# Norm and router logits of a transformer layer on eight cores, with statistics ahead and the tokens stationary

**Profile.** One profiled execution on the slowest core, in us unless ns is written; L12 is line 12 of the kernel. 1 busy time (PEld: TensorE's weight loads), 2 busy tenths in 40 slices (PEclk: granted clock), 3 DMA queues, 4 the chain that ended last, 5 costly groups with the idle time before them and its releaser, 6 DMA issues.

```text
span 6500.4 us, 67542 instructions; the slowest of 8 cores (6413.4 to 6500.4 us)
## 1 busy us (share of the span) xinstructions
PE 3901.4 (60%) x24797; PEld 2168.3 (33%) x25075; DVE 1321.9 (20%) x2717; ACT 1000.7 (15%) x2353; POOL 1070.5 (16%) x1095
## 2 busy tenths in 40 slices
PE   3441455544547488867988555555555555555589
PEld 1110333433435233323333333333333333333333
DVE  2222111111101111122111222222222222222234
ACT  2220000000000011110111221122222122222211
POOL 0003444444445310111111000000000000000000
PEclk9999777777667677877777566566666666666678
DMA  1056667676674544554445111111111111110233
GB/s 46 33 178 160 137 145 135 144 145 126 138 154 90 136 64 64 60 123 72 56 65 73 10 10 10 10 10 10 10 10 10 10 10 10 10 10 1 52 123 142
DMA packets 394030, 456.76 MB, mean 70 GB/s; under 512 B 313792, under 2 KB 314096, under 8 KB 377328
## 3 DMA queue, kind: packets, MB, share of 16 engines
q0 software_dynamic: 361024, 285.53, 28.0%
q1 hardware_dynamic: 32688, 166.90, 7.4%
HBM read 1091.21 MB, written 115.87 MB: 186 GB/s over the span
## 4 chain that ended last, share of the span: by engine, by line
PE 48%; DMA 14%; issue 11%; DVE 11%; POOL 8%; ACT 5%; DVEq 1%; another core or an unknown queue 0%; ACTq 0%; POOLq 0%; SPq 0%
PE psC L540 8%; DMA wk_sb<-w_down,wrow 7%; PE psE L595 4%; PE psD L588 4%; POOL wk_sb L325 4%; PE psC L610 4%; PE psA L557 4%; PE psB L557 4%; POOL wk_sb L319 4%; PE psA L526 3%; DVE wk_sb L957 3%; ACT wk_sb L697 3%; PE psB L526 3%; DVE wk_sb L949 3%; DMA wk_sb<-sh_up 3%
## 5 line engine op out<-in xcount | busy, mean ns | idle before, releaser
L588 PE MATMUL psD<-ident_b,wk_sb 128*128 128x128 bf16 x2176 | 298.4, 307 | 775.8 <-DVE wk_sb L949 775.8
L509 PE MATMUL psC<-wk_sb,big_sb 128*128 128x512 bf16 x1457 | 401.0, 444 | 320.3 <-DMA wk_sb<-w_down,wrow 315.2
L540 PE MATMUL psC<-wk_sb 128*128 128x512 bf16 x2006 | 528.8, 432 | 17.8 <-ACT wk_sb L669 14.4
L588 PEld LDWEIGHTS psD<-ident_b,wk_sb 128*128 128x128 bf16 x2176 | 218.4, 139 | 928.0 <-issue 928.0
L595 PE MATMUL psE<-wk_sb 128*128 128x128 bf16 x2176 | 292.7, 304 | 362.1 <-DVE wk_sb L957 362.1
L526 PE MATMUL psA<-xn_sb,wk_sb 128*128 128x512 bf16 x1004 | 288.2, 448 | 285.4 <-DMA wk_sb<-sh_up 283.5
L319 POOL DMA_INDIRECT wk_sb<-w_up,wrow x376 | 374.0, 995 | 504.4 <-PE psB L498 359.5
L498 PE MATMUL psA<-big_sb,wk_sb 128*128 128x128 bf16 x3008 | 226.0, 250 | 382.0 <-DMA wk_sb<-w_up,wrow 382.0
L375 POOL DMA_DIRECT2D wk_sb<-Wqkv x96 | 84.1, 907 | 2243.8 <-PE psB L566 2158.1
L325 POOL DMA_INDIRECT wk_sb<-w_down,wrow x376 | 378.6, 1007 | 315.6 <-PE psC L509 204.2
L697 ACT ACTIVATE wk_sb<-psC 128x512 f32<-128x512 f32 (+3 forms) x640 | 335.1, 532 | 281.2 <-DVE psC L941 255.8
(11 more groups left out here) (159 smaller groups left out, 4225.4 us busy)
## 6 DMA issues: line engine op xcount, KB each, us to landing
y_scr<-big_sb SPq DMA_DIRECT2D x47, 1024.0 KB
wk_sb<-x SPq DMA_DIRECT2D x32, 1024.0 KB, 6.9
wk_sb<-sh_up POOLq DMA_DIRECT2D x128, 256.0 KB, 5.2
wk_sb<-sh_down POOLq DMA_DIRECT2D x16, 2048.0 KB, 24.9
wk_sb<-Wqkv POOLq DMA_DIRECT2D x96, 256.0 KB, 7.1
xg_scr<-wk_sb SPq DMA_DIRECT2D x47, 512.0 KB, 16.7
big_sb<-xg_scr SPq DMA_DIRECT2D x47, 512.0 KB
out<-wk_sb SPq DMA_DIRECT2D x16, 1024.0 KB, 4.9
```

The costliest lines, as they stand in the source:

```text
L509: mm = t.matmul(psC[:, c * 512:c * 512 + 512], aj[j % 2][:, ii, :], jdn[:, ii, c * 512:c * 512 + 512], start=(ii == 0), stop=(ii == 7))
L540: mm = t.matmul(psC[:, c0:c0 + 512], Ae[:, ii, tt * 128:tt * 128 + 128], wdn[:, ii, c0:c0 + 512], start=(ii == 0), stop=(ii == 7))
L588: mm = t.transpose(psD[:, i * 128:i * 128 + 128], A_sb[:, r * 128:r * 128 + 128], ident_b)
```

**Starting point.**

| | us |
|---|---|
| median of three runs | 6544.48 |
| all three runs | 6544.48, 6465.65, 6735.35 |
| profiled execution, time of the slowest core | 6501.91 |
| profiled execution, span of core 0 | 6500.4 |
| busy: TensorE matmul, VectorE, ScalarE, GpSimd | 3901.4, 1321.9, 1000.7, 1070.5 |
| mean granted TensorE clock, by die | 0.724 and 0.761 |

**Task.**

```python
xn = _layernorm(x, axis=-1)
s = attention(xn, Wqkv, bqkv, Wo, bo)            # 16 heads of 128
logits = jnp.einsum('th,eh->te', xn, router_weight)
scores = jax.nn.sigmoid(logits)                  # top 2 of 16, by groups of 4
routed = sum over the two chosen experts of  w_e * relu2(xn @ w_up[e]) @ w_down[e]
shared = relu2(xn @ shared_up) @ shared_down
g = silu(routed + shared)
x = x + s * g
```

**Patch.** The router weights and the q/k/v biases arrive already laid out as the core needs them, so their transposes on the core are gone. The statistics come from `bn_stats` and `bn_aggr` on VectorE two tiles ahead, and the norm itself on ScalarE is issued one tile ahead; `x` has four buffers instead of two. The transposes come in batches of four blocks of one tile, each batch filling a PSUM bank; ScalarE copies the bank out in f32, and VectorE casts that copy to bf16. The logit matmuls follow two batches later, with the tokens stationary (128 x 128) and the router weights moving (16 columns), straight into the layout the router wants; the copies and transposes of the logits are gone.

```diff
-        xbuf = [wk(0, [128, DM], F32), wk(8192, [128, DM], F32)]
...
+        xbuf = [wk(i * 8192, [128, DM], F32) for i in range(4)]
+        xt32 = [wk(o, [128, 4, 128], F32) for o in (49152, 51200, 57344, 59392)]
...
@@ sync
-            for ht in range(NT):
-                if ht >= 2:
-                    s.wait_ge(rw_t, ht - 1)
-                s.dma_start(rst[:, ht % 2, :], rw_d[:, ht * 128:(ht + 1) * 128]).then_inc(rw_in[ht % 2], 16)
+            s.dma_start(rwT.rearrange("p a b -> p (a b)"), rw_d).then_inc(rw_in, 16)
+            s.dma_start(bq_cols, bqkv_d).then_inc(bias_in, 16)
             for tt in range(NT):
-                if tt >= 2:
-                    s.wait_ge(xn_done, tt - 1)
-                s.dma_start(xbuf[tt % 2], x_d[tt * 128:(tt + 1) * 128, :]).then_inc(x_in[tt % 2], 16)
+                if tt >= 4:
+                    s.wait_ge(xn_done, tt - 3)
+                s.dma_start(xbuf[tt % 4], x_d[tt * 128:(tt + 1) * 128, :]).then_inc(x_in[tt % 4], 16)
             s.wait_ge(consts, 15)
             for j in range(NJ):
                 s.dma_start(xg_d[j * 128:(j + 1) * 128, :], zero).then_inc(zeroed, 16)
@@ tensor
-                    t.transpose(pc[:, 0:128], xnb[0][:, ht * 128:(ht + 1) * 128], ident_f)
-                    t.transpose(pc[:, 128:256], xnb[1][:, ht * 128:(ht + 1) * 128], ident_f).then_inc(xt_psum, 1)
-                    t.wait_ge(xt_f, gi + 1)
...
-                    t.matmul(psA[0:16, 0:256], rwT[:, ht, :], xt32[ht % 2],
-                             start=(ht == 0), stop=(ht == NT - 1)).then_inc(lgt_mm, 1)
+            def turn_x(q):
+
+                tt, b = divmod(q, 4)
+                if b == 0:
+                    t.wait_ge(xn_done, tt + 1)
+                if q >= 4:
+                    t.wait_ge(xt_f, q - 3)
+                for i in range(4):
+                    h0 = (b * 4 + i) * 128
+                    mm = t.transpose(psC[:, b * 512 + i * 128:b * 512 + i * 128 + 128], xnb[tt % 2][:, h0:h0 + 128],
+                                     ident_f)
+                mm.then_inc(xt_psum, 1)
+
+            def logit(q):
+                tt, b = divmod(q, 4)
+                t.wait_ge(xt_f, q + 1)
+                for i in range(4):
+                    ht = b * 4 + i
+                    mm = t.matmul(psA[:, tt * NE:tt * NE + NE], xt32[b][:, i, :], rwT[:, ht, :],
+                                  start=(ht == 0), stop=(ht == NT - 1))
+                mm.then_inc(lgt_mm, 1)
+
+            for q in range(4 * NT):
+                turn_x(q)
+                if q >= 2:
+                    logit(q - 2)
@@ scalar
+            def normed(tt):
...
+                a.activation(rs, va, AF.Ln).then_inc(act_own, 1)
...
+                a.activation(rs, rs, AF.Exp, scale=-0.5).then_inc(act_own, 1)
...
+                a.activation(nb, nm, AF.Identity, scale=rs).then_inc(act_own, 1)
...
+                a.activation(xnb[tt % 2], xbuf[tt % 4], AF.Identity, bias=nb, scale=rs).then_inc(xn_done, 1)
+
+            normed(0)
+            for tt in range(NT):
+                if tt + 1 < NT:
+                    normed(tt + 1)
+                for b in range(4):
+                    q = tt * 4 + b
+                    a.wait_ge(xt_psum, q + 1)
+                    if q >= 4:
+                        a.wait_ge(lgt_mm, q - 3)
+                        a.wait_ge(xt_bf, q - 3)
+                    a.activation(xt32[b].rearrange("p a b -> p (a b)"), psC[:, b * 512:b * 512 + 512],
                                  AF.Identity).then_inc(xt_f, 1)
@@ vector
+            def stats(tt):
...
+                for c in range(4):
+                    chained(v.bn_stats(bs[:, c * 6:c * 6 + 6], xbuf[tt % 4][:, c * 512:c * 512 + 512]))
+                settle()
+                chained(v.bn_aggr(mv, bs.rearrange("p (a b) -> p a b", b=6)))
...
+            stats(0)
+            stats(1)
+            for tt in range(NT):
+                if tt + 2 < NT:
+                    stats(tt + 2)
+                for b in range(4):
+                    v.wait_ge(xt_f, tt * 4 + b + 1)
+                    v.tensor_copy(xn_sb[:, b * 4:b * 4 + 4, tt * 128:tt * 128 + 128], xt32[b]).then_inc(xt_bf, 1)
```

More of the change, by code:

```diff
@@ L41, in build_program @@
     wqkv_d = nc.dram_tensor("Wqkv", [DM, 3 * DM], F32, kind="ExternalInput").ap()
-    bqkv_d = nc.dram_tensor("bqkv", [3 * DM], F32, kind="ExternalInput").ap()
+    bqkv_d = nc.dram_tensor("bqkv", [128, 48], F32, kind="ExternalInput").ap()
     wo_d = nc.dram_tensor("Wo", [DM, DM], F32, kind="ExternalInput").ap()
     bo_d = nc.dram_tensor("bo", [DM], F32, kind="ExternalInput").ap()
-    rw_d = nc.dram_tensor("rw", [NE, DM], F32, kind="ExternalInput").ap()
+    rw_d = nc.dram_tensor("rw", [128, NT * NE], F32, kind="ExternalInput").ap()
     ebias_d = nc.dram_tensor("e_bias", [NE], F32, kind="ExternalInput").ap()
@@ L79, in build_program @@
         wrow = sb("wrow", [128, NJ, 8], I32)
[L80 to L83, removed]
         st = sb("stats", [128, 32], F32)
+        bst = sb("bst", [128, 2, 24], F32)
         psA = ps("psA", [128, 512], F32)
@@ L105, in wk @@
             return a
-        xbuf = [wk(0, [128, DM], F32), wk(8192, [128, DM], F32)]
-        xnb = [wk(16384, [128, DM], F32), wk(24576, [128, DM], F32)]
-        dump = [wk(32768, [128, DM], F32), wk(43008, [128, DM], F32)]
-        xt32 = [wk(40960, [128, 256], F32), wk(41984, [128, 256], F32)]
+        xbuf = [wk(i * 8192, [128, DM], F32) for i in range(4)]
+        xnb = [wk(32768, [128, DM], F32), wk(40960, [128, DM], F32)]
+        xt32 = [wk(o, [128, 4, 128], F32) for o in (49152, 51200, 57344, 59392)]
         zero = wk(67584, [128, DM], BF16)
@@ L179, in build_program @@
         bias_in = sem("bias_in")
-        rw_in = [sem("rw_in0"), sem("rw_in1")]
-        bias_t = sem("bias_t")
+        rw_in = sem("rw_in")
         bias_ok = sem("bias_ok")
-        rw_t = sem("rw_t")
-        rw_ok = sem("rw_ok")
-        x_in = [sem("x_in0"), sem("x_in1")]
+        x_in = [sem(f"x_in{i}") for i in range(4)]
         dve_own = sem("dve_own")
         act_own = sem("act_own")
-        sq_done = sem("sq_done")
         var_done = sem("var_done")
         rstd_done = sem("rstd_done")
-        nbias_done = sem("nbias_done")
         xn_done = sem("xn_done")
@@ L197, in build_program @@
         lgt_mm = sem("lgt_mm")
-        lgt_row = sem("lgt_row")
-        lgt_t = sem("lgt_t")
-        lgt_ok = sem("lgt_ok")
         sig_done = sem("sig_done")
@@ L390, in _ @@
                         ).then_inc(ebias_in, 16)
-            s.dma_start(bstage, bqkv_d.rearrange("(a b) -> a b", b=128)).then_inc(bias_in, 16)
-            for ht in range(NT):
-                if ht >= 2:
-                    s.wait_ge(rw_t, ht - 1)
-                s.dma_start(rst[:, ht % 2, :], rw_d[:, ht * 128:(ht + 1) * 128]).then_inc(rw_in[ht % 2], 16)
+            s.dma_start(rwT.rearrange("p a b -> p (a b)"), rw_d).then_inc(rw_in, 16)
+            s.dma_start(bq_cols, bqkv_d).then_inc(bias_in, 16)
             for tt in range(NT):
-                if tt >= 2:
-                    s.wait_ge(xn_done, tt - 1)
-                s.dma_start(xbuf[tt % 2], x_d[tt * 128:(tt + 1) * 128, :]).then_inc(x_in[tt % 2], 16)
+                if tt >= 4:
+                    s.wait_ge(xn_done, tt - 3)
+                s.dma_start(xbuf[tt % 4], x_d[tt * 128:(tt + 1) * 128, :]).then_inc(x_in[tt % 4], 16)
             s.wait_ge(consts, 15)
@@ L437, in _ @@
             t.wait_ge(consts, 15)
[L438 to L455, removed]
-                    t.transpose(pc[:, 0:128], xnb[0][:, ht * 128:(ht + 1) * 128], ident_f)
-                    t.transpose(pc[:, 128:256], xnb[1][:, ht * 128:(ht + 1) * 128], ident_f).then_inc(xt_psum, 1)
-                    t.wait_ge(xt_f, gi + 1)
-                    if ht == 0 and tp:
-                        t.wait_ge(lgt_row, 2 * tp)
-                    t.matmul(psA[0:16, 0:256], rwT[:, ht, :], xt32[ht % 2],
-                             start=(ht == 0), stop=(ht == NT - 1)).then_inc(lgt_mm, 1)
[L463 to L468, removed]
@@ L469, in _ @@
-            t.wait_ge(lgt_ok, NT)
+            t.wait_ge(rw_in, 16)
+            def turn_x(q):
[9 more added lines that the diff above has]
+                mm.then_inc(xt_psum, 1)
@@ L470, in _ @@
+            logit(4 * NT - 2)
+            logit(4 * NT - 1)
             t.wait_ge(mask_ok, 1)
@@ L474, in _ @@
             t.wait_ge(slots_ok, 1)
-            t.wait_ge(xt_bf, 128)
-            t.wait_ge(xt_f, 128)
+            t.wait_ge(xt_bf, 4 * NT)
+            t.wait_ge(bias_ok, 1)
+            t.wait_ge(bias_in, 16)
             def gather_t(j):
@@ L615, in _ @@
         def _(a):
[L616 to L638, removed]
@@ new lines, in normed @@
+            def normed(tt):
+                o = tt % 2 * 6
+                va, nm, rs, nb = (st[:, o + i:o + i + 1] for i in range(2, 6))
+                a.wait_ge(var_done, tt + 1)
+                a.activation(rs, va, AF.Ln).then_inc(act_own, 1)
```

(39 more changed lines are left out.)

**Predicted.** It took a round trip between engines to bound the first 516 us, and TensorE afterwards. A gain of about 275 us, the rest unchanged, from the 6544 us median and profiled 6500 us gave 6255 us, range 6170 to 6340.

**Outcome.** Run time went down by 5.2%.

The changed kernel ran in 6255.74 us (median of 4 runs, 6138.15 to 6414.67) against 6526.24 us (median of 4, 6465.65 to 6735.35). The ratio is 0.948, with a 95% interval of 0.937 to 0.959; the ratio leaves out the runs in which one die (four of the eight cores) fell behind the other and the medians do not, which is why the medians alone give a smaller gain. 5.2% of 6526 us is 339 us, with the interval 267 to 412 us.

What follows compares the result with a forecast made beforehand.

Steps and rivals of the forecast that it cites:

- The bound before: First 516 us: a round trip bounds the loop, 128 steps of 2.84 us in strict order, 364 us.
- What bounds the loop afterwards: Changed first-stage loop: TensorE should bound it, at most about 14 us per tile; ScalarE (ACT) keeps up.
- The size of a tile: Changed first-stage loop, per 128 tokens: transposes 6.7 us plus logits 7.2 us, at most about 14 us, likely 13.
- The tie with the zeroed scratch: Before the scatter: 24.6 MB of zero writes end near 260 to 270 us, as routing does; may cost 10 us.
- The rest moves up unchanged: Everything from the scatter on starts about 275 us earlier and otherwise stays the same.
- The way to the slower side: After the light first stage: granted clock a tenth lower adds 310 us, end near 6580 us; slower outcome's chance 0.02.

**Why the prediction was right.**

**The bound before.** The prediction said that no engine bound the first stage but a round trip, 128 steps of 2.84 us in strict order, with the norms of a pair on top. The runs bear this out, and it is the main cause of the gain: TensorE stood for 298 of the 516 us ahead of the sigmoid and stands for 19 of 177 now, which is 279 of the 339 us that this stage became shorter. With the logits put back right behind their transposes the sigmoid came 83 us later, with statistics and norms put back behind the tile before it 103 us later, with both 166 us, with both and handoffs of two blocks in place of four 225 us. The same smaller handoffs by themselves, with the lag kept, cost 9 us. The other 114 us were not undone in a run of their own: by the traces some 60 are TensorE standing for the bf16 copy ahead of the f32 copy, 21 are the start of the loop, which was that much later, and the rest is open.

**What bounds the loop afterwards.** It said that TensorE would, and that ScalarE would keep up. TensorE is busy for 153 of 154 us of the loop, and the logits wait for ScalarE's copies for 0.7 us in all.

**The size of a tile: the term that was off.** It took 13 us a tile, from 0.42 us for a transpose and twice 0.22 us for the weights of a logit "when nothing overlaps", and a loop that ends near 230 us. A tile takes 9.81 us, four batches of 2.453, and the sigmoid starts at 176.8 us. The sixteen transposes, priced at 6.7 us, take 3.7 (0.93 us for four), and the sixteen logits, priced at 7.2, take 6.1 (1.52 us for four). The 0.42 us is what one transpose lasts; four back to back take 1.09 us from the first start to the last end, since the next one starts 0.22 us later; in the kernel before, the two transposes of a step already started 0.27 us apart (225.94 and 226.21 us). A mean duration was read as the distance between starts. This made the forecast of the scatter 260 us where it was 208, and the gain 275 us where it was 339: 53 of these 64 us are the loop, and most of the rest is the wait for the scratch that did not come.

**The tie with the zeroed scratch.** It expected the writes of zeros to be issued from near 180 us, to end near 260 to 270 us, at about the same time as the router, and to cost up to 10 us of waiting. The last load of `x` went out at 116.9 us, the writes were issued from 117.4 to 178.3 us, and the DMA traffic ended near 192 us, so the scatter at 208.4 us waited for no transfer. The mechanism exists: when the logits in the other orientation brought the router 52 us forward, the scatter did wait for these writes, 7 us on the slowest core.

**The rest moves up unchanged.** The program behind the scatter does, its time only roughly. On one and the same core the expert, shared and attention stretches took 1660, 1240 and 2645 us before and 1670, 1235 and 2665 us after, but the output projection took 231.5 us at a granted clock of 0.98 before and 278 us at 0.80 after; on another core the shared experts became 171 us shorter, at 0.88 instead of 0.76. From slowest core to slowest core the scatter moved by 339 us and the end by 317.

**The way to the slower side** was a granted clock a tenth lower behind a shorter light stage, 310 us. It did not come: over the whole span the two dies (four cores each) had 0.724 and 0.761 before and 0.737 and 0.735 after, and single stages went either way, as above. Its premise, that the clock is 1.0 in the first stage and falls after it, does not hold either: the 1.00 there has no record of the clock behind it, and the weight loads of that stage, 0.18 to 0.22 us each, last as long as those at the lower level, where at the upper one such a load took 0.105 us.

**Why 6255 us and 6256 us agree so closely.** That is luck. The forecast took 275 us off a figure between 6500 and 6544 us, the first stage gave 339, 64 us more, and the four runs of the changed kernel lie between 6138 and 6415 us, far wider than the match. The range held; the term to learn from is the 53 us by which the loop ended sooner.

**What the prediction did not see.** It priced the logits with the tokens stationary, 7.2 us a tile, and did not weigh them against the other orientation. Taken by itself this part of the change costs time: with the router weights stationary, as before, and everything else as changed, the sigmoid starts at 125.0 us, not 176.8, and the scatter, after its wait for the zeros, at 163.7, not 208.4. The kernel's whole time (6105 us, one run) is too close to the changed kernel's lowest, 6138 us, to add to that.

**What to carry to other kernels.**

Where every engine is below half busy in a stage, look for one item that goes round several engines before the next is issued, and let the second use of it follow two items later: the lag alone was worth 83 us here, and with lag and norms ahead half the batch cost only 9 us. Cost a new TensorE loop by the distance between starts in a stretch where the same instruction runs back to back, not by mean durations. When two orientations of a matmul are open, time both in their loop: the one with fewer moving columns was quicker at the start, 2.45 against 2.84 us a batch, and lost afterwards, 2.45 against 1.57, because the clock had risen in the other loop alone.

**What was not expected of the hardware.**

TensorE stayed at the lower of its two clock levels for the whole loop of the changed kernel, although its busy share was 99% (153 of 154 us). With the router weights stationary it rose to the upper one at 25.9 us, and from there the same four f32 weight loads take 0.42 us and not 0.90. The granted clock of the profile reads 1.00 in both loops: it reads so ahead of the first clock record of a trace, which in the changed kernel comes at 296.4 us, long after this loop. So a 1.00 at the head of a trace is to be checked against durations. The Trainium skill (TensorE: Matmul & The Clock Gate, What's actually happening) has the two levels, 1.2 and 2.4 GHz, and says that activity releases the upper one; the run with the router weights stationary agrees, by its step from 2.84 to 1.57 us a batch. The loop of the changed kernel, as busy by the profile, shows no such step. What in the changed loop keeps the clock down was not isolated; the two loops differ in the shape of the logit matmuls alone, 128 columns loaded and 16 moved against 16 loaded and 128 moved, and in one small copy and one small transpose a tile.

A round trip from TensorE to ScalarE and back, with one copy of 128x512 f32 of 0.60 us in it, lets TensorE stand for 0.95 us, and one with a copy of half the size (0.39 us) for 0.74 us; with the larger copy a batch became 1.29 us longer, 0.34 more than the stand.
